# Reordering the state-space loop: input norm three tiles ahead, transposes at the head of a step, silu ahead of decays

## What was changed

- `statistics` and the norm of the input of tile t+3 are done in step t (those of tile 2 before the loop), behind `gated`; before, those of tile t+2 stood at the head of step t. GpSimd's `rsqrt` moves with them.
- `input_transposed(t + 2)` is the first thing in step t on TensorE and ScalarE; before, it came after `chunk_updates`. Both its transposes and those of `left_at_chunk_end` write bank 1, so the latter wait for the former's copy.
- ScalarE does the silu of the convolved tile ahead of `decays` from step 2 on, and in steps 0 and 1 the squares ahead of `magnitudes`.
- VectorE does all convolution taps behind `shared(t, 1)`, and the inner product of distance 4 behind `shared(t, 4)`.
- In steps 0 and 1 the `time_steps` products come behind `output`.
- In the last step `shared(t, 0)` comes ahead of `left_at_chunk_end`, and the last `shared_down` ahead of the router's transposes.

```diff
--- before.py
+++ after.py
@@ -990,6 +990,8 @@
 
     N_W = 16 * 4
 
+    OWN_F, OWN_C, OWN_B = 2 * MC + 3, 2 * Q - 1 + MC, 2 * (Q - 2) + 3
+
     def gpsimd(pool):
         def cleared():
 
@@ -1055,8 +1057,6 @@
             chunk_products(t, q, range(FIRST_PAIRS, Q))
 
         def step(t, q, more, more2):
-            if more2:
-                rsqrt(0, t + 2)
             if t > 0:
                 last_products(t, q)
             if more:
@@ -1064,6 +1064,8 @@
 
                 pool.wait_ge(s_u_mm, 4 * t + 4)
                 b_by_chunk(t + 1)
+                if t + 3 < NT:
+                    rsqrt(0, t + 3)
                 chunk_products(t + 1, 1 - q, range(FIRST_PAIRS))
             rsqrt(1, t)
             rsqrt(2, t)
@@ -1178,6 +1180,7 @@
         def left_at_chunk_end(t):
 
             pe.wait_ge(s_vend, 8 * t + 8)
+            pe.wait_ge(s_xmT, min(t + 3, NT))
             if t == 0:
 
                 pe.wait_ge(s_pr, 12)
@@ -1308,12 +1311,15 @@
             mm.then_inc(s_up, 1)
 
         def step(t, q, more, more2):
+            if more2:
+                input_transposed(t + 2)
+            if not more:
+                shared(t, 0)
             left_at_chunk_end(t)
-            shared(t, 0)
+            if more:
+                shared(t, 0)
             chunk_updates(t)
             if more2:
-                input_transposed(t + 2)
-
                 pe.wait_ge(s_u, 4 * t + 2)
                 projection_in(t + 2, 0)
                 projection_in(t + 2, 1)
@@ -1334,12 +1340,17 @@
             mean(t, q)
             if more2:
                 projection_x(t + 2, q)
-            shared(t, 4, half_the_time_steps if more2 else None)
+            if t >= 2:
+                shared(t, 4, half_the_time_steps if more2 else None)
             output(t, q)
+            if t < 2:
+                shared(t, 4, half_the_time_steps)
             shared(t, 5)
             if more2:
                 pe.wait_ge(s_bt, t + 3)
                 projection_in(t + 2, 2)
+            if not more:
+                shared_down(2 * UN - 1)
             ffn_input_transposed(t)
             if more2:
                 pe.wait_ge(s_pos, t + 3)
@@ -1349,8 +1360,7 @@
             pe.wait_ge(s_lg, t + 1)
 
         return pieces(input_transposed=input_transposed, projection_in=projection_in, input_evicted=input_evicted,
-                      projection_x=projection_x, time_steps=time_steps, pairs=pairs, offset_out=offset_out, step=step,
-                      shared_down=shared_down)
+                      projection_x=projection_x, time_steps=time_steps, pairs=pairs, offset_out=offset_out, step=step)
 
     def scalar(act):
         def decay_rates():
@@ -1490,25 +1500,36 @@
             nc.scalar.copy(logits[:, t, :], ps[:, B_VAR, 0:E]).then_inc(s_lg, 1)
 
         def step(t, q, more, more2):
+            if more2:
+                input_transposed(t + 2)
+            if not more:
+                shared(t, 0)
             left_at_chunk_end(t)
-            shared(t, 0)
+            if more:
+                shared(t, 0)
             chunk_updates(t)
             if more2:
-                input_transposed(t + 2)
+                act.wait_ge(s_chain, OWN_C * (t + 1))
                 projections_in(t + 2, q, [0, 1])
             shared(t, 1)
             states_transposed(t)
             shared(t, 2)
+            if more2 and t >= 2:
+                convolved(t + 2, q)
             if more:
                 decays(t + 1)
                 pair_weights(t + 1)
-            if more2:
+            if more2 and t < 2:
                 convolved(t + 2, q)
             shared(t, 3)
             if more2:
                 projection_x(t + 2)
+            if t < 2:
+                squares(t, q)
+            if more2:
                 magnitudes(t + 2)
-            squares(t, q)
+            if t >= 2:
+                squares(t, q)
             shared(t, 4)
             if more2:
                 softplus(t + 2)
@@ -1524,7 +1545,6 @@
                       convolved=convolved, projection_x=projection_x, magnitudes=magnitudes, softplus=softplus,
                       pair_weights=pair_weights, decays=decays, offset_in=offset_in, gains=gains, step=step)
 
-    OWN_F, OWN_C, OWN_B = 2 * MC + 3, 2 * Q - 1 + MC, 2 * (Q - 2) + 3
 
     def vector(dve):
         def offset_out():
@@ -1734,6 +1754,10 @@
                 nc.vector.scalar_tensor_tensor(xres[:, 2 * p + i, :], ps[:, B_DOWN + i, :], 0.5, xres[:, 2 * p + i, :],
                                                ALU.mult, ALU.add).then_inc(s_yadd, 1)
 
+        def input_normed(t):
+            dve.wait_ge(s_tr, t)
+            normalise(0, xms[t], t, s_xm)
+
         def first_inputs():
             for t in range(2):
                 statistics(0, t)
@@ -1750,14 +1774,10 @@
             skip(t, q)
 
         def step(t, q, more, more2):
-            if more2:
-                statistics(0, t + 2)
             if 0 < t < NT - 1:
                 inside_chunks(t, q, range(FIRST_PAIRS + 1, Q))
             if t > 0:
                 skip(t, q)
-            if more2:
-                normalise(0, xms[t + 2], t + 2, s_xm)
             offset_added(t)
             if more:
                 softplus(t + 1)
@@ -1765,26 +1785,30 @@
             states(t, q)
             if more:
                 running_sums(t + 1, 1 - q)
-            if more2:
-                convolution(t + 2, q, [0])
             shared(t, 1)
             if more2:
-                convolution(t + 2, q, [1, 2])
+                convolution(t + 2, q, range(3))
             shared(t, 2)
             gated(t, q)
+            if t + 3 < NT:
+                statistics(0, t + 3)
             if more:
                 states_wanted(t + 1)
                 inside_chunks(t + 1, 1 - q, [0])
             shared(t, 3)
             if more:
                 inside_chunks(t + 1, 1 - q, [1])
+            if t + 3 < NT:
+                input_normed(t + 3)
             centred(t, q)
             if more:
                 inside_chunks(t + 1, 1 - q, [2])
             squares_summed(t)
             if more:
-                inside_chunks(t + 1, 1 - q, range(3, FIRST_PAIRS))
+                inside_chunks(t + 1, 1 - q, range(3, FIRST_PAIRS - 1))
             shared(t, 4)
+            if more:
+                inside_chunks(t + 1, 1 - q, [FIRST_PAIRS - 1])
             variance(t)
             if more:
                 inside_chunks(t + 1, 1 - q, [FIRST_PAIRS], ["moved"])
@@ -1802,7 +1826,7 @@
 
         return pieces(first_inputs=first_inputs, decay_rates=decay_rates, convolution=convolution, softplus=softplus,
                       running_sums=running_sums, states_wanted=states_wanted, inside_chunks=inside_chunks,
-                      offset_out=offset_out, chunks_finished=chunks_finished, step=step, last=last)
+                      offset_out=offset_out, chunks_finished=chunks_finished, statistics=statistics, input_normed=input_normed, step=step, last=last)
 
     return pieces(sync=sync, gpsimd=gpsimd, tensor=tensor, scalar=scalar, vector=vector)
 
@@ -1924,6 +1948,7 @@
             A.rsqrt(3, Z - 1)
             A.biased(Z)
             B.first_products()
+            B.rsqrt(0, 2)
             B.last_products(0, 0)
             A.rsqrt(3, Z)
             for t in range(NT):
@@ -1976,7 +2001,6 @@
             pe.wait_ge(a.s_ownx, 2 * NT - 1)
             for t in range(1, NT):
                 B.step(*flags(t))
-            B.shared_down(2 * UN - 1)
 
         @block.scalar
         def _(act):
@@ -2042,7 +2066,9 @@
             B.convolution(1, 1, range(3))
             B.inside_chunks(0, 0, range(1, 5))
             B.offset_out()
+            B.statistics(0, 2)
             B.chunks_finished(0, 0)
+            B.input_normed(2)
             A.x3_sum(Z)
             A.result(Z)
             for t in range(NT):
```

## The computation

```python
x = x + attn_ref(layernorm(x), ctx, ...)
# the state-space layer, on layernorm(x)
xe, z = split(x @ W_in, 2)                    # 512 -> 2 x 1024
xc = silu(conv_b + sum(conv_w[:, j] * shifted(xe, j) for j in range(4)))
proj = xc @ W_xproj                           # dt_raw, B, C
dt = softplus(dt_raw @ W_dt + b_dt)
decay = exp(A * cumsum(dt in chunks of 64))
state = state * decay_t + (dt_t * x_t) * B_t  # scan over 64 tokens
y = (state @ C_t + xc * D_skip) * silu(z)
x = x + layernorm(y) @ W_out
# then the experts, on layernorm(x), with two shared ones
x = x + moe(layernorm(x), ...)
```

## Where the time went without the edit

| | before |
|---|---|
| median of 3 runs | 1507.48 us (1505.62 to 1508.11) |
| the profiled execution | 1507.38 us, span 1505.7 us |
| PE busy | 1411.9 us (94% of the span) |
| DVE busy | 709.4 us (47%) |
| ACT busy | 384.7 us (26%) |
| POOL busy | 264.2 us (18%) |
| mean granted TensorE clock | 0.984 |

### One profiled run, no edit

The page is one execution under the profiler, slowest core; times in us unless marked ns, Lnnn a source line. Parts: engine busy times, 40 slices in busy tenths (PEclk is TensorE's granted clock), DMA queues, the critical chain, the costliest instruction groups (busy, mean ns, idle before and its releaser), DMA issues. The chain is left out here.

```text
span 1505.7 us, 20863 instructions
## 1 busy us (share of the span) xinstructions
PE 1411.9 (94%) x8112; PEld 1053.6 (70%) x8112; DVE 709.4 (47%) x1470; ACT 384.7 (26%) x812; POOL 264.2 (18%) x379
## 2 busy tenths in 40 slices
PE   8899999997687999999989989999999999999998
PEld 4456666676676767777766768577877868778776
DVE  0245544549988877778777335611112112121124
ACT  1111222255555444444432210001111111111110
POOL 2011111214243141314234003220000000000003
PEclk9999999998799999999999999999999999999999
DMA  9732227400100122221233239555668577576635
GB/s 368 269 138 113 113 112 294 141 1 1 43 8 8 36 71 64 70 64 50 72 118 91 85 138 359 214 204 207 245 240 290 208 278 276 208 292 238 248 129 161
DMA packets 129888, 235.73 MB, mean 157 GB/s; under 512 B 8203, under 2 KB 40971, under 8 KB 125206
## 3 DMA queue, kind: packets, MB, share of 16 engines
q1 hardware_dynamic: 121846, 214.21, 39.8%
q0 software_dynamic: 4864, 15.21, 2.9%
q10 hardware_dynamic: 3104, 5.31, 0.9%
HBM read 217.34 MB, written 18.94 MB: 157 GB/s over the span
## 5 line engine op out<-in xcount | busy, mean ns | idle before, releaser
L2320 PEld LDWEIGHTS psC<-C_hTs,C_w 128*128 128x128 f32 x1536 | 209.3, 190 | 6.7 <-issue 6.7
L2320 PE MATMUL psC<-C_hTs,C_w 128*128 128x160 f32 x1536 | 212.1, 300 | 0.0
L2526 DVE TENSOR_TENSOR C_hTs<-C_sl,psC 128x160 f32<-128x160 f32 x128 | 41.1, 321 | 209.9 <-ACT C_sl L2396 209.9
L2328 PE MATMUL psC<-C_w,C_hTs 128*128 128x512 f32 x256 | 114.1, 598 | 0.9 <-DVE C_hTs L2526 0.8
L1098 PE MATMUL psAB<-arena,w_in_a 128*128 128x128 f32 x768 | 107.5, 276 | 7.0 <-ACT arena L1378 7.0
L2396 ACT ACTIVATE C_sl<-psC 128x160 f32<-128x160 f32 x128 | 38.9, 304 | 266.0 <-PE psC L2320 193.9
L1098 PEld LDWEIGHTS psAB<-arena,w_in_a 128*128 128x128 f32 x768 | 96.4, 192 | 10.5 <-ACT arena L1463 8.3
L2249 POOL DMA_INDIRECT C_gathered<-expert_rows,C_slot_i x16 | 16.7, 1046 | 478.7 <-DMA expert_rows<-C_gathered 474.2
L341 PEld LDWEIGHTS psAB<-arena 128*128 128x128 f32 x768 | 88.1, 192 | 14.0 <-issue 7.1
L341 PE MATMUL psAB<-arena 128*128 128x128 f32 x768 | 92.6, 278 | 2.1 <-ACT arena L522 1.4
L2328 PEld LDWEIGHTS psC<-C_w,C_hTs 128*128 128x128 f32 x256 | 47.3, 190 | 55.6 <-issue 54.6
(11 more groups left out here) (283 smaller groups left out, 2329.9 us busy)
## 6 DMA issues: line engine op xcount, KB each, us to landing
C_w<-in_ew SPq DMA_DIRECT2D x48, 1024.0 KB, 9.5
C_w<-in_ew SPq DMA_DIRECT2D x16, 2048.0 KB, 10.9
arena<-in_sw SPq DMA_DIRECT2D x96, 256.0 KB, 3.3
arena<-in_ctxT SPq DMA_DIRECT2D x16, 1024.0 KB, 6.9
arena<-in_ctx SPq DMA_DIRECT2D x16, 1024.0 KB, 6.9
w_in_a<-in_ew SPq DMA_DIRECT2D x16, 1024.0 KB, 7.3
C_w<-in_sw SPq DMA_DIRECT2D x8, 1024.0 KB, 16.2
C_w<-in_sw SPq DMA_DIRECT2D x3, 2048.0 KB, 13.0
```

What stands on the lines that cost most here:

```text
L2320: mm = nc.tensor.matmul(ps[:, 2 + m % 3, a * CAP:(a + 1) * CAP], w_of(q, a, k, m), xsT[q][:, k, :], start=(k == 0), stop=(k == KD - 1))
L2328: mm = nc.tensor.matmul(ps[:, 5 + q, :], eT[q][:, m, 0:P], w2[q][:, m, :], start=(m == 0), stop=(m == MH - 1))
L2526: nc.vector.tensor_tensor(eT[q][:, m, :], sl[m % 2][:, 0:CAP], ps[:, 2 + m % 3, CAP:2 * CAP], ALU.mult).then_inc(s_e, 1)
```

## Expected

TensorE sets the pace from step 2 on, VectorE limits steps 0 and 1. Terms 4.4+4.6+1.5+1.5-1+0.5 = 11.5 us, less half a microsecond for small waits, give 11 us: 1496.5 us, between 1491.5 and 1502.5.

## Measured

Run time went down by 0.82%.

| | before | after |
|---|---|---|
| median | 1507.8 us (1505.62 to 1508.87, 4 runs) | 1494.66 us (1494.06 to 1496.75, 4 runs) |
| ratio, 95% interval | | 0.9918 (0.9903 to 0.9933) |
| profiled execution: time, span | 1507.38 us, 1505.7 us | 1496.75 us, 1495.0 us |
| TensorE busy in the profile | 1411.9 us | 1422.0 us |
| TensorE idle (span less busy) | 93.8 us | 73.0 us |

The kernel became 13.1 us faster. The profiled execution after was the longest of its four; the other three had spans of 1492.3 to 1493.4 us. So the two profiles compare 1505.7 with 1495.0 us, 10.7 us of the 13.1.

What follows compares the result with a forecast made beforehand.

Steps and rivals of the forecast that it cites:

- the early norm: Norm statistics behind the gated product: steps 0 and 1 gain about 1.5 us of VectorE's order.
- The silu ahead of the decays: Steps 2 to 5: takes away the wait for the silu before the projection, 4.4 us.
- the units' products ahead of taps: Units' products ahead of taps and of the fourth inner product take away TensorE's waits for them, 4.6 us.
- Transposes at the head of a step: Remove a 6.1 us wait over five steps, but shared bank 1 brings new waits; counted as nothing except in steps 1, 2.
- 1.5 us of waiting for GpSimd: Steps 1 and 2: the transposes at the head cover this wait, 1.5 us gained.
- The last step's unit ahead of the transposes: Last step: the unit needs a VectorE product that starts later than the transposes did; costs about 1 us.
- the last down product: Last step: placed ahead of the router, returns about as much as the unit costs; 0.5 us in the sum.

Runs made afterwards that it cites:

- without norm: Changed kernel with the input norm back to two tiles ahead and the input's transposes back behind the chunk updates: 1497.42 us, ratio 0.9937.
- without ends: Changed kernel with its first and last steps (0, 1 and the last) put back in their old order: 1498.46 us, ratio 0.9952.

## Looking back

### Why the forecast of 11 us held, and where its terms were off

The forecast was 1496.5 us (11 us less); the kernel takes 1494.66 us (13.1 us less by the medians, 10.7 us in the two profiled executions). The main cause of the gain is that in steps 2 to 5, where TensorE sets the pace, it no longer waits for the silu of the convolved tile and for VectorE's product of the shared expert's unit. With the silu moved alone the kernel took 1501.3 us and with the units' products moved alone 1501.2 us, against 1507.3 us before: 6.0 and 6.1 us less.

That the total came out this near is partly luck. The silu and the units' products brought 2 us more than forecast in the profiles, and the 3 us that were forecast for the early norm and the early transposes mostly did not come.

**The silu ahead of the decays was forecast at 4.4 us, the units' products ahead of taps at 4.6.** Right in kind, both too small. By the lengths of steps 2 to 5 they are worth 5.4 and 5.6 us. The terms were the idle times of the waiting rows (1.11 and 0.86 to 1.17 us), and those count from the modelled end of the last matmul. From start to start the projection moved by 1.28 us (1.72 to 0.44), and a step got 1.36 us shorter.

**Transposes at the head of a step were to bring nothing outside steps 1 and 2, since the wait moves to the shared bank.** That is what the trace shows: 1.21 us ahead of the projection became 0.77 us ahead of the next transposes and 0.23 us ahead of the projection. From the router of one step to the first projection product of the next it takes 6.33 us in place of 6.50 us (step 3). In step 4 it cost something that the forecast did not have. The four products behind the transposes took 3.42 us instead of 1.88 at the lower clock, and the step is 1.6 us longer than in the same kernel with norm and transposes put back (72.9 us against 71.3).

**In steps 1 and 2 the transposes were to cover 1.5 us of waiting for GpSimd, and the early norm to give 1.5 us in steps 0 and 1.** This step failed. The waits went (none for GpSimd at the head; 11.9 us for the gated product became 3.5), but steps 0 and 1 together are only 0.5 us shorter. VectorE is the limit there, busy 109.1 us of 123.2 before and 111.7 of 122.7 after, and TensorE's time went from idle to the lower clock: 10.9 us less idle, 10.4 us more busy, the granted clock of step 1 down from 0.94 to 0.82. Of these two heads only that of step 2 got shorter: 6.98 us from the router to the first projection product became 6.33. And the waits are no gain of this part alone. With norm and transposes put back as they were and the rest of the change kept, there is no wait for GpSimd at these heads either, those for the gated product are 4.0 us, and steps 0 and 1 are 1.0 us shorter than with the part. The 1.5 us for the early norm had no row behind them.

With norm and transposes alone in the kernel before, it took 1510.3 us, 3.0 us more. In the profiled execution, a long one of 1516.65 us, TensorE was idle 11.3 us less and busy 20.5 us more, and 5.5 of the 9.2 us lost lie in steps 0 and 1. With the part taken out of the full change the kernel took 1497.4 us, within what the intervals leave open, so inside the full change it neither costs 3 us nor clearly pays. The forecast priced waits and not what their new places do to the clock.

The Trainium skill, "TensorE: Matmul & The Clock Gate", section "What's actually happening", says that a gate sets TensorE's clock by how busy the array has been recently. The rows agree as far as they go: in step 1 after the change the 32 products from the states take 6.47 us behind a wait of 2.28 us, where they took 3.79 us behind one of 1.60 us before. The last wait alone doesn't tell the clock, though: with norm and transposes put back the same products took 5.59 us behind a wait of 1.65 us.

**The last step's unit ahead of the transposes was to cost about 1 us, and the last down product to return half in the sum (about as much in the text).** The mechanism is in the trace: the unit waits for VectorE's product, and starts 2.9 us behind the router where the transposes started 2.3 us behind it in the kernel before. The sizes are near. Up to the products behind both the head takes 11.8 us for 11.1, the end from the last up products to the first expert product 10.9 us for 11.4, and the step is 64.6 us long against 64.3. The unit's products ran at the lower clock, but they did so before as well (3.75 and 3.62 us, 1.88 at full clock). With the first and last steps put back in their old order this step took 61.6 us in the profiled execution, as the clock stayed up; in four other kernels with the old order it took 63.3 to 66.2 us. What the new order costs beyond such differences the runs don't settle.

**The reordering of steps 0 and 1 around the output had no term in the sum.** In the kernel before, VectorE waited 3.5 us in these two steps for the variance's column; after the change it waits 0.1 us. With the first and last steps put back in their old order steps 0 and 1 took 126.9 us in place of 122.6, VectorE waiting 2.76 us for that column in step 0, and the kernel took 1498.5 us. So beside the early norm this reordering is worth 4.3 us in these steps, which is what keeps the early norm's 5.5 us from showing in the full change. How much it is worth without the early norm no run tried.

The sum in steps 3 and 5 closes. Silu and units alone and the shorter head give 1.37 + 1.04 + 0.17 = 2.6 us in step 3, measured 2.5, and 1.37 + 1.11 + 0.17 = 2.65 us in step 5, measured 2.6. In step 2 they give 1.35 + 2.47 + 0.65 = 4.5 us, measured 4.4. Step 4 should give 2.5 and gives 0.8, and its clock is 0.98 where it was 1.00; with norm and transposes put back it gives 2.4.

What stays open: how the 13.1 us divide between norm and ends beyond silu and units. The ratios 0.9918 (full), 0.9937 (without norm) and 0.9952 (without ends) have intervals of 0.0015 to 0.0018 to either side, 2.3 to 2.7 us, and were taken in different series. Each profile is one execution, and executions of one kernel differ by some us with the clock.

### What to carry to other kernels

On the engine that sets the pace, a wait is worth its start-to-start distance less the distance that remains, which a bare idle time understates here by 0.2 us in 1.3. Where another engine sets the pace, removing waits of TensorE can leave the time alone and lower its clock; compare idle and busy time together, as an equal number of products with more busy time is the sign. In an in-order queue, put what the pacing engine will wait for ahead of what has slack, and check what ends last: in the last step the moved unit needed a product that came after everything the transposes needed. And before a slow stretch is put down to an edit, look whether it was slow without the edit too, as the last step was here.

### What was not expected of the hardware

Waits of under a microsecond can go with the lower clock in an engine that is otherwise busy, and the same waits need not. Waits of 0.26 and 0.77 us around four transposes stand at the heads of steps 2 to 5 in the kernel after the change. In step 4 the four products behind them take 3.42 us, and so it is in all four kernels with this order (3.10 to 3.42 us), while the four kernels without it take 1.88 us. In steps 2, 3 and 5 the products behind take 2.06 us as before. What sets step 4 apart stays open.

And one kernel's executions differ with the clock: in one series of 11 the kernel before took 1503.8 to 1504.1 us at a mean granted clock of 0.987 in five executions, and 1507.3 to 1508.4 us at 0.982 to 0.984 in five others.
